# Idle identity matmuls at sixteen listed positions, and another merged order of two streams, in a two-layer transformer kernel on eight cores

### What does this kernel compute?

```python
x = x + L0_xattn(layernorm(x), ctx, ctx)       # 16 heads of 8, causal, relative-position term Er
x = x + L0_ffn(layernorm(x))                   # 16 experts, top 2, gelu, plus the ffn's own residual
x = x + L1_xattn(layernorm(x), ctx, masks)     # decoder block: self-attention, cross-attention, relu ffn, 3 norms
x = x + L1_ffn(layernorm(x))                   # 16 experts, 2 of 4 groups, top 4, silu, and a shared expert
return x

# L1_xattn, one of its two attentions
scores = jnp.einsum('bhqd,bhkd->bhqk', q, k) / math.sqrt(dk)
scores = jnp.where(mask == 0, jnp.float32(-1000000000.0), scores)
attn = jax.nn.softmax(scores, axis=-1)
ctx = jnp.einsum('bhqk,bhkd->bhqd', attn, v)
```

### What does the change do?

`TURNS` gets other numbers, which again add up to 140. A new table, `PADS`, names 16 positions with 61 matmuls in all, and `padded` inserts a `busy` step at each, from the highest position to the lowest, with Python's `list.insert`. The `busy` step of before stays.

```diff
-TURNS = [
-    10, 2, 2, 2, 1, 1, 2, 1, 1, 2, 1, 1, 1, 3, 1, 1, 1, 1, 2, 1, 1, 2, 1, 1, 1, 1, 1, 2, 4, 1, 1, 2, 2, 1, 2, 1, 1,
-    1, 1, 2, 2, 2, 2, 2, 3, 1, 2, 1, 1, 1, 1, 1, 2, 1, 2, 1, 1, 1, 5, 1, 1, 3, 2, 1, 1, 2, 1, 1, 1, 2, 1, 2, 2, 2,
-    1, 9, 1, 8,
-]
-
-STEPS = number(layer0() + merge(TURNS, layer1(0), layer1(1)))
+TURNS = [9, 1, 3, 1, 2, 1, 1, 3, 1, 1, 1, 1, 1, 1, 1, 4, 1, 1, 1, 1, 2, 2, 1, 1, 1, 1, 1, 1, 2, 1, 1, 1, 3, 1, 1, 1, 1, 1, 1, 1, 1, 1, 1, 1, 2, 3, 2, 1, 2, 1, 1, 1, 1, 1, 2, 1, 1, 1, 2, 1, 3, 1, 1, 1, 2, 1, 1, 1, 2, 1, 1, 1, 1, 3, 2, 1, 1, 2, 1, 2, 2, 2, 1, 3, 1, 14]
+
+PADS = {57: 9, 98: 1, 128: 1, 135: 1, 152: 2, 211: 1, 225: 2, 265: 1, 281: 3, 317: 2, 335: 8, 344: 15, 364: 4, 371: 1, 384: 2, 400: 8}
+
+def padded(steps):
+
+    for at, count in sorted(PADS.items(), reverse=True):
+        steps.insert(at, ("busy", ALL, count))
+    return steps
+
+
+STEPS = number(padded(layer0() + merge(TURNS, layer1(0), layer1(1))))
```

### What did one profiled run look like?

How to read it: one execution, slowest core, us unless ns; L and a number is a source line. 1 busy time by engine, 2 the same in 40 slices (tenths; PEclk the granted TensorE clock), 3 DMA queues, 4 the chain that set the end, 5 groups by cost and what they waited for, 6 DMA issues and landing times.

```text
span 181.5 us, 4497 instructions; the slowest of 8 cores (177.1 to 181.5 us)
## 1 busy us (share of the span) xinstructions
PE 146.6 (81%) x1658; PEld 115.8 (64%) x1658; DVE 105.4 (58%) x447; ACT 95.7 (53%) x252; POOL 23.3 (13%) x53
## 2 busy tenths in 40 slices
PE   0799989976899999866969963989498766886694
PEld 0486668855799999753647742546377545765684
DVE  2375463274333235659847965657159757887752
ACT  2434754645653536047857940579268633548620
POOL 6200033000300000016000000012000101015421
PEclk9999999999999999999996995589759995799969
DMA  6866786788420000002620000001100000000000
GB/s 131 230 200 145 248 233 200 166 243 264 102 40 4 0 0 0 0 2 61 141 61 4 0 0 0 7 0 34 56 0 0 0 4 2 2 0 4 16 0 14
DMA packets 6469, 11.85 MB, mean 65 GB/s; under 512 B 1664, under 2 KB 4368, under 8 KB 6304
## 3 DMA queue, kind: packets, MB, share of 16 engines
q1 hardware_dynamic: 6160, 11.37, 23.4%
q10 hardware_dynamic: 288, 0.20, 0.5%
HBM read 10.85 MB, written 0.72 MB: 64 GB/s over the span
## 4 chain that ended last, share of the span: by engine, by line
PE 58%; DVE 14%; ACT 8%; DMA 7%; issue 5%; SPq 4%; POOL 2%; DVEq 0%; ACTq 0%; POOLq 0%
PE bank L1172 8%; PE bank L1156 7%; PE bank L1076 5%; PE bank L1065 5%; PE bank L979 5%; PE bank L1213 4%; DMA q_half<-q_dram 4%; PE bank L1092 4%; PE bank L989 3%; PE bank L1003 3%; SPq L475 2%; ACT soft L742 2%; PE bank L869 2%; DMA xs<-x_in 2%; PE bank L1230 2%
## 5 line engine op out<-in xcount | busy, mean ns | idle before, releaser
L1448 DVE CUSTOM_DVE_ANT_0 soft<-bank,mbias 128x256 f32<-128x256 f32 x64 | 24.2, 420 | 16.0 <-PE bank L1065 15.8
L742 ACT ACTIVATE soft<-soft,nmax 128x256 f32<-128x256 f32 x64 | 27.7, 498 | 8.5 <-DVE nmax L1448 6.3
L1076 PE MATMUL bank<-idt,soft 128*128 128x128 f32 x128 | 22.8, 307 | 0.3 <-ACT soft L742 0.2
L1076 PEld LDWEIGHTS bank<-idt,soft 128*128 128x128 f32 x128 | 16.2, 156 | 7.0 <-issue 3.3
L710 ACT ACTIVATE soft<-hid,nmax 128x160 f32<-128x160 f32 (+7 forms) x32 | 10.7, 403 | 13.4 <-DVE nmax L1414 11.3
L1583 DVE SCALAR_TENSOR_TENSOR bs<-bank,comb,bs 128x128 f32<-128x128 f32 x30 | 9.2, 347 | 14.7 <-PE bank L1172 14.4
L1414 DVE CUSTOM_DVE_ANT_0 hid<-bank,shift_bias 128x160 f32<-128x160 f32 (+7 forms) x32 | 8.0, 305 | 11.8 <-PE bank L989 11.8
L1156 PE MATMUL bank<-xT,w_s 128*128 128x256 f32 (+1 forms) x64 | 13.6, 357 | 0.1
L1213 PE MATMUL bank<-xT,wm_s 128*128 128x128 f32 x72 | 11.9, 324 | 0.0
L734 ACT ACTIVATE pT<-bank 128x512 f32<-128x512 f32 x16 | 9.5, 594 | 4.5 <-PE bank L1076 4.3
L1455 DVE COPY pT<-bank 128x512 f32<-128x512 f32 x16 | 11.0, 687 | 0.9 <-PE bank L1076 0.9
(11 more groups left out here) (189 smaller groups left out, 285.5 us busy)
## 6 DMA issues: line engine op xcount, KB each, us to landing
w_s<-w_in SPq DMA_DIRECT2D x8, 512.0 KB, 5.6
wm_s<-wm_in SPq DMA_DIRECT2D x3, 576.0 KB, 4.9
k_stack<-k_dram SPq DMA_DIRECT2D x6, 192.0 KB
row<-rows_in SPq DMA_DIRECT2D x1, 640.0 KB, 5.9
q_half<-q_dram SPq DMA_DIRECT2D x6, 96.0 KB
wf_s<-wf_in SPq DMA_DIRECT2D x1, 512.0 KB, 4.3
wa_s<-wa_in SPq DMA_DIRECT2D x1, 384.0 KB, 5.0
k_dram<-k_parts SPq DMA_DIRECT2D x6, 64.0 KB, 3.1
```

What stands on the lines that cost most here:

```text
L742: t.done(act.activation(p_s[:, m % 3, lo:hi], sc_s[:, m % 3, lo:hi], ACT.Exp, bias=nmax[:, m % HEADS, j:j + 1], scale=-1.0), exped)
L1076: ins = pe.transpose(bank_[:, to:to + P], p_s[:, e % 3, lo:lo + P], idt[:, :])
L1448: t.done(v.tensor_tensor_reduce(sc_s[:, m % 3, lo:hi], bank_[:, at:at + SEQ], add, -SCALE, BIG, ALU.add, ALU.min, nmax[:, m % HEADS, j:j + ...
```

### How long did it take before?

| what | value |
|---|---|
| time, median of 3 runs (range) | 182.4 us (182.04 to 183.05) |
| the profiled execution's own time | 183.32 us |
| its span on the slowest core, core 1 | 181.5 us |
| spans of the 8 cores | 177.1 to 181.5 us |
| granted PE clock, core 1 / cores 0 and 3 | 0.915 / 0.942 |
| busy PE, PEld | 146.6 us (81%), 115.8 us (64%) |
| busy DVE, ACT, POOL | 105.4 us (58%), 95.7 us (53%), 23.3 us (13%) |
| chain that ended last, share of PE, DVE, ACT, DMA | 58%, 14%, 8%, 7% |

### What did the forecast say?

PE was taken as the path near the end, with 47 idle matmuls after the stores. From 182.4 us, plus 8.4, plus 0.5 on the path, minus 1 from clock and waits gave 190.3 us, range 187.0 to 193.5 us.

### What happened to the run time?

New time over old: 1.055, so slower.

| | kernel before | changed kernel |
|---|---|---|
| time, median | 182.22 us | 191.58 us |
| range of the executions | 179.97 to 183.05 us | 190.79 to 191.88 us |
| ratio | | 1.055 (95% interval 1.0448 to 1.0653) |
| span of the profiled execution, slowest core | 181.5 us (core 1) | 190.1 us (core 3) |
| busy PE | 146.6 us, 1658 records | 158.5 us, 1780 records |

The changed kernel is slower by 9.4 us by the medians and by 5.5% by the ratio.

A forecast was written before the change was run, and what follows sets the result against it.

The forecast's parts named there:

- The main cause: End of the step list: eleven of sixteen new positions lie beyond it and append 47 matmuls after both stores, plus 8.4 us.
- Their price: Identity matmuls on PE: one idle matmul costs 0.227 us, so the 47 appended ones take 10.7 us.
- The expected full clock: The 47 appended matmuls: most run at full clock, as they follow matmuls without a gap; at half clock up to 21 us.
- What is hidden: End of the kernel: the store's tail hides 2.3 us of the 47 matmuls' 10.7 us, leaving plus 8.4 us.
- That idle work counts: Behind both stores: the program isn't over before PE has done the 47 appended matmuls.
- The nine matmuls between the layers: Between the layers: nine join eight, 17 take 3.9 us, about PE's stand for the layer norm, so they cost nothing.
- The order and the inner groups: Inside the list: plus 0.5 us for idle matmuls on the path, minus 1 us (0 to 3) from clock and waits.
- The rival by the clock: Whole kernel: clock kept up everywhere gains some 13 us, giving 177.8 us; chance 0.03 for faster by over 0.5%.

### Why was the prediction right, and where it missed?

**The main cause.** The table names positions up to 400, but the list of steps has 207 entries, and an insert beyond the end of a Python list appends. 47 of the 61 identity matmuls, eleven of the sixteen groups, therefore ran after everything else, as a tail of 10.7 us of which the final store hides 2.3 us. With only this tail added to the kernel before, it took 191.39 us against 181.63 us, ratio 1.0511; the whole change measured 1.055. With only the tail taken out of the changed kernel it took 182.97 us. The tail is the main cause, and both ways of testing it agree.

**Their price: right.** 0.227 us for each was read from the eight identity matmuls that were there, so 10.7 us for 47; in the changed kernel's trace they take 10.66 us. The expected full clock held: the granted clock was 1.00 through the tail on all eight cores, and on the slowest one already over the 3.17 us ahead of it. The Trainium skill ("FP8 and Floating Point Precision", TensorE Precision Notes) says that a true 32-bit matmul makes four passes through the array; an estimate by that, if one column enters per period of the 2.4 GHz clock, is 4 x 128 / 2.4 = 213 ns, or 0.213 us. The trace agrees within 7% on the duration, 0.227 us; it shows two records for each matmul, so the four passes themselves aren't seen in it.

**What is hidden: right.** The store's 2.3 us were taken off, so 8.4 us were to stay. The trace of the changed kernel shows 8.4 us from where the store would have ended to the end of the span, and so does that of the kernel with the tail alone. Measured as time the tail is 9.3 us (7.6 to 11.0), which holds 8.4, and by the mean span of the cores it is 8.6 us. With only ten such matmuls at the end of the kernel before the ratio was 1.0021 (0.9978 to 1.0065), and the span ended 2.55 us after the last addition instead of 2.29 us: of their 2.3 us nearly all is hidden.

**That idle work counts: right.** Nobody reads what these matmuls write and both stores were issued before most of them ran, yet the execution lasted until PE had finished: the profiled execution took 1.8 us more than the span of its slowest core, 191.88 against 190.1 us, and before the change it was 1.8 us too, 183.32 against 181.5 us. The Trainium skill ("Runtime: NRT & Kernel Launch", The ~15µs preamble/postamble breakdown) lists a barrier behind the kernel that waits for all engines to be done. The barrier itself is no row of the trace; what the case shows agrees with it: the span goes on for 8.4 us after the store, with PE alone at work, and the time grows with it.

**The nine matmuls between the layers: right.** They were said to fit a stretch in which PE stands anyway. From the start of the identity matmuls there to the next transposes it is 3.78 us before and 3.80 us after, and the wait of 1.83 us is gone.

**The order and the inner groups: missed.** The prediction put their sum at minus 0.5 us: 0.5 us of idle matmuls on the path and 1 us given back by waits and clock. Measured, the kernel with the new order alone lost 1.0% (0.4 to 1.7%), about 1.9 us, and the one with the new order and the 14 matmuls inside the list 1.05%; by the mean span of the cores these are 1.7 and 1.9 us. This term has the wrong sign and is off by about 2.4 us. What failed was taking it as likely that another order gives something back without laying the two orders side by side at a single wait. In its place the traces show stream 0's self-attention in layer 1 1.9 us longer in the median of the cores (28.1 and 30.0 us) for the same steps, with PE waiting 6.45 us there instead of 4.03 us. Of what was added about 2 us are waits for ACT and 0.8 us is the wait for the transfer of stream 1's queries; part of it is made up by other waits and matmuls that got shorter. That these waits are the whole 1% is argued and not shown, as no kernel with a part of the new order was run. The predicted 190.3 us was 1.3 us under the measured 191.58 us; with this term at its measured size the sum would have been 192.7 us, 1.1 us above. The two measured parts, 5.1% and 1.0%, add up to 6.1%, within the interval of the whole (4.5 to 6.5%); by the mean span of the cores, 8.6 and 1.9 us add up to 10.5 us, and the changed kernel's 187.9 us is 10.4 us above the 177.5 us that the kernel before took in the executions of the experiments.

**The rival by the clock: fell as a forecast.** It said that idle matmuls and order keep the clock up and make the kernel faster, down to 177.8 us, at a rate of about 0.4 us for every microsecond at half clock, read from two cores of one execution (10.4 us more at half clock, 4.4 us longer). The kernel took 191.58 us. The clock did rise: in the mean over the eight cores the granted clock was 0.946 with the new order alone and 0.956 with the 14 inner matmuls as well, which is 0.010 x 2 x 179 = 3.6 us less at half clock. By the rival's rate this is worth 1.5 us. The time was 182.97 us in both, and the mean span of the cores 179.2 and 179.4 us, so no net gain is seen. The rate itself stays open: five of the 14 matmuls can cost up to 1.1 us, and one of them was seen to cost its whole 0.23 us (2.05 against 1.82 us between the same two groups of PE's work). A gain of 1.5 us less such a cost is smaller than the runs can tell, whose two ratios have intervals of 0.6% and 0.8% to either side, 1.2 us and more.

### What carries over to other kernels?

When a table of positions is merged into a list, compare the largest position with the list's length before anything else: Python's insert raises no error and appends. Idle matmuls are free only inside a wait of their engine, as nine were here; outside one even a single matmul cost its 0.23 us. Behind the last real work they are hidden for as long as the store takes (2.3 us here, nearly the whole of ten matmuls of 128 columns), and after that each costs its full 0.227 us. The granted clock and the busy share of PE both rose with this change while the time rose by 5.5%, so neither stands for the time. Before another order of steps is called harmless, sum up the waits of the engine that is on the path: here they grew from 4.0 to 6.5 us in one stage.

### What was not expected of the hardware?

Less time at half clock gave no net gain that can be measured: the mean granted clock rose from 0.946 to 0.956 with 14 idle matmuls inside the kernel, and the time stayed at 182.97 us. Whether the recovered stretches lay off the path, or their gain went into the idle matmuls that stood on it, wasn't followed further.
